# Layer 0 of a graph kernel: the counted block's Y one turn later, in a row with the gathered block's, and the gathered tiles spread between the counting chunks

### Which function is being tuned?

```python
# N = 12500 nodes, E = 412500 edges sorted by dst, D = 64, R = 65 relations
h = relu(layernorm(x))
# layer 0: aggregation with out- and in-degree norms
h_src = h * clip(out_deg, 1) ** -0.5
agg = segment_sum(h_src[src], dst)
x = x + agg * clip(in_deg, 1) ** -0.5
h = relu(layernorm(x))
# layers 1 and 2: relational convolutions
for l in range(2):
    # mean over (dst, relation) of h[src], then times W[l][relation]; the kernel
    # computes Y = h @ [W[l][0..64], root, res_W] per node first and gathers rows of Y
    conv = sum_r mean_r(h[src]) @ W[l][r] + h @ root[l] + bias[l]
    h = relu(conv) + relu(h @ res_W[l] + res_b[l])
out = x + h
```

### Which lines change?

The counted block of turn s is no longer finished in turn s. Its sums are read from PSUM, normalised and turned while turn s+1 counts, and its Y runs in turn s+1, directly ahead of the Y of that turn's gathered block; `hT` gets a second half for it. The apply becomes the last piece of a turn. Groups 0 and 1 are added in thirds after chunks 1 to 6, group 2 between the two Ys. The roots and the copies of `hT` are placed between ScalarE's read-backs. VectorE makes the next turn's first four chunks of one-hot matrices, and all its gathered one-hot matrices, at the end of the turn. After the last turn one Y is left over. The order of the stores does not change.

```diff
-                def both(i, u, gathers):
-                    s = i * 2 + u
-                    if gathers:
-                        add_group(s, u, 0, i)
+                def apply_with_y(m, ys, more, tiles_of=None):
+
+                    parts, at = len(ys) * YC, 0
+                    pe.wait_ge(hist_by_act, m * EVICTS + EVICTS - 2)
+                    for n, v in ys:
+                        pe.wait_ge(hT_ready[0], n + 1)
+                        for c in range(YC):
+                            transform_chunk(0, n, c, v)
+                            at += 1
+                            if tiles_of and at == parts // 2:
+                                add_tiles(*tiles_of)
+                    pe.wait_ge(hist_by_act, m * EVICTS + EVICTS)
...
+                    apply_counts(m)
+
+                THIRDS = [(0, 4), (4, 8), (8, K)] if K > 8 else [(0, 1), (1, 2), (2, K)]
+
+                def both(s, u, half, gathers, first=False):
+                    more = gathers or Q + 1 < NH
+                    if not first:
+                        pe.wait_ge(y_read[0], s * (2 * YC) - YC + 1)
+                    count_chunk(s, 0)
                     pe.wait_ge(applied_read, s + 1)
                     turn_block(0, s, u)
-                    pe.wait_ge(y_read[0], s * 2 * YC + 1)
-                    for k in range(CHUNKS // 2):
+                    for k in range(1, CHUNKS):
                         count_chunk(s, k)
-                    if gathers:
-                        add_group(s, u, 1, i)
-                    for k in range(CHUNKS // 2, CHUNKS):
-                        count_chunk(s, k)
+                        if k == 3 and not first:
+                            pe.wait_ge(hT_ready[0], s * 2 - 1)
+                            turn_h(0, s * 2 - 1)
+                        if k == 6:
+                            if not first:
+                                pe.wait_ge(hT_ready[0], s * 2)
+                            turn_h(0, s * 2)
+                        if gathers and k <= 6:
+                            add_tiles(s, u, (k - 1) // 3, half, *THIRDS[(k - 1) % 3])
                     pe.wait_ge(block_read[0], s + 2)
-                    if gathers or Q + 1 < NH:
+                    if more:
                         turn_slots(s + 1)
-                    all_read_back(s)
-                    transform(0, s * 2)
-                    if gathers or Q + 1 < NH:
-                        pe.wait_ge(slots_read, s + 2)
-                    apply_counts(s)
-                    if gathers:
-                        add_group(s, u, 2, i)
-                    transform(0, s * 2 + 1)
+                    apply_with_y(s, ([] if first else [(s * 2 - 1, 1)]) + [(s * 2, 0)], more,
+                                 (s, u, J - 1, half, 0, K) if gathers else None)
```

ScalarE:

```diff
-                    roots0(s * 2)
                     for f in range(FILLS):
                         read_back(s, f)
-                    emit_y(0, s * 2, 0, s)
-                    roots0(s * 2 + 1)
-                    emit_y(0, s * 2 + 1, 1, s)
+                        if f == 1 and not first:
+                            spread_root(var_root(s))
+                        if f == 3:
+                            deg_root(var_root(s) + 1)
+                        if f == 5 and not first:
+                            copy_hT(0, s * 2 - 1, 1)
+                        if f == 7:
+                            spread_root(var_root(s) + 2)
+                        if f == 13:
+                            copy_hT(0, s * 2, 0)
+                    deg_root(counted_root(s))
+                    if not first:
+                        emit_y(0, s * 2 - 1, 1, s - 1, copied=True)
+                    emit_y(0, s * 2, 0, s, copied=True)
```

VectorE:

```diff
+                def both(s, par, loads, first=False, follows=True, gathers=True):
+                    root = var_root(s)
+                    if not first:
+                        take_counted(s - 1)
+                        add_to_x(s + Q, root - 1)
+                    chunk_onehots(s, par, RING)
+                    if not first:
+                        norm_x(s * 2 - 1, s + Q, root)
+                    take_gathered(s)
+                    ask_deg_root(edge_cnt[:, 2:3])
+                    chunk_onehots(s, par, RING + 1)
+                    add_to_x(s, root + 1)
+                    chunk_onehots(s, par, RING + 2)
+                    norm_x(s * 2, s, root + 2)
+                    for k in range(RING + 3, CHUNKS):
+                        chunk_onehots(s, par, k)
+                    ask_deg_root(edge_cnt[:, par:par + 1])
+                    if follows:
+                        ahead(s + 1, 1 - par, loads, gathers)
```

More of the change, by code:

```diff
@@ L87, in gnn_kernel @@
     NE = NBK + NBK % 2
-    BY_DVE = ()
-    ACT_EV, DVE_EV = 2 * FILLS - len(BY_DVE), len(BY_DVE)
+    EVICTS = 2 * FILLS
     GB = 4
@@ L394, in gnn_kernel, with var_root, counted_root @@
         Y_AFTER = ((), (0, 1), range(2, YG))
+        TURNS = Q + 1
+        def var_root(n):
+            return 4 * n + 2 if not isinstance(n, int) or n <= TURNS else 4 * TURNS + 2 + 2 * (n - TURNS)
+        def counted_root(n):
+            return var_root(n) + 3 if not isinstance(n, int) or n < TURNS else var_root(n) + 1
         def wait_alone(eng, sem, value):
@@ L863, in read_sums, with copy_hT, emit_y @@
                   .then_inc(sums_read[l], 1)
-            def copy_hT(l, s):
+            def copy_hT(l, s, v=0):
                 act.wait_ge(hT_done[l], s + 1 + 1)
-                nc.scalar.activation(hT[:, :, :].rearrange("p a n -> p (a n)"), t_ps[:, 0:2 * P], ACT.Copy)\
+                nc.scalar.activation(hT[:, v, :, :].rearrange("p a n -> p (a n)"), t_ps[:, 0:2 * P], ACT.Copy)\
                   .then_inc(hT_ready[l], 1)
-            def emit_y(l, s, u, i, parts=range(YG)):
+            def emit_y(l, s, u, i, parts=range(YG), copied=False):
                 for g in parts:
-                    if g == 0:
+                    if g == 0 and not copied:
                         copy_hT(l, s)
@@ L892, in read_back, with deg_root, spread_root @@
                             hist_ps[f % 2][half][:, 0:FC * NBK], ACT.Copy).then_inc(hist_by_act, 1)
-                def roots0(n):
-                    root_of(n * 2 + 3, col[:, 1:2], col[:, 0:1])
-                    root_of(n * 2 + 4, col[:, 2:3], mv[:, 1:2], bias=eps[:, :])
+                def deg_root(n):
+                    root_of(n, col[:, 1:2], col[:, 0:1])
+                def spread_root(n):
+                    root_of(n, col[:, 2:3], mv[:, 1:2], bias=eps[:, :])
                 act.wait_ge(agg_done[0], J)
@@ L904, in _, with act_both @@
                 turn(3, pair_i)
-                def act_both(i, u, gathers):
-                    s = i * 2 + u
-                    read_sums(0, s, 1 - u)
+                def act_both(s, par, half, gathers, first=False):
+                    read_sums(0, s, 1 - par)
                     if gathers:
                         for j in range(J):
-                            stage(0, s + 1, 1 - u, j)
-                    roots0(s * 2)
+                            stage(0, s + 1, 1 - par, j)
                     for f in range(FILLS):
@@ L914, in act_both @@
                         read_back(s, f)
-                    emit_y(0, s * 2, 0, s)
-                    roots0(s * 2 + 1)
-                    emit_y(0, s * 2 + 1, 1, s)
-                with act.Fori(0, Q // 2) as i:
-                    for u in range(2):
[L921 to L925, removed]
-                        read_back(m, f)
-                    roots0(n)
-                    emit_y(0, n, n % 2, n // 2)
+                        if f == 1 and not first:
+                            spread_root(var_root(s))
@@ new lines, in act_both @@
+                    emit_y(0, s * 2, 0, s, copied=True)
+                act_both(0, 0, 0, True, True)
+                with act.Fori(0, Q // 2 - 1) as i:
+                    for u in range(2):
+                        act_both(i * 2 + 1 + u, 1 - u, i + u, True)
+                act_both(Q - 1, 1, Q // 2 - 1, True)
+                act_both(Q, 0, Q // 2, False)
+                for m in range(Q + 1, NH + 1):
+                    n = Q + m
+                    for f in range(FILLS if m < NH else 0):
+                        read_back(m, f)
+                        if f == 1:
+                            spread_root(var_root(m))
+                        if f == 5:
+                            copy_hT(0, n, n % 2)
+                    if m < NH:
+                        deg_root(counted_root(m))
+                    else:
+                        spread_root(var_root(m))
+                        copy_hT(0, n, n % 2)
+                    emit_y(0, n, n % 2, n // 2, copied=True)
@@ L1041, in _, with turn_h, transform_chunk @@
               .then_inc(over_summed, 1)
+            def turn_h(l, s, v=0):
+                pe.wait_ge(h_ready[l], s + 1 + 1)
+                for a in range(2):
```

(157 more changed lines are left out.)

11 lines of the change are left out of this document (3 added, 8 removed).

### What did one profiled run look like?

The page is one execution under the profiler, slowest core; times in us unless marked ns, Lnnn a source line. Parts: engine busy times, 40 slices in busy tenths (PEclk is TensorE's granted clock), DMA queues, the critical chain, the costliest instruction groups (busy, mean ns, idle before and its releaser), DMA issues.

```text
span 11348.2 us, 139752 instructions
## 1 busy us (share of the span) xinstructions
PE 4905.0 (43%) x38637; PEld 3399.6 (30%) x38637; DVE 5292.3 (47%) x19849; ACT 2366.0 (21%) x5982; POOL 8190.4 (72%) x8399
## 2 busy tenths in 40 slices
PE   5567777777754444444444444322222222222222
PEld 4444444444432222222222222221222222212212
DVE  9844434444457766666677766522222222122221
ACT  6644444444421111111111111100000000000000
POOL 6666666666637777777777777677777777777777
PEclk6678787787766666666666666655555555555555
DMA  3233333333334444444444444311111111111111
GB/s 80 49 97 107 101 105 107 99 105 101 107 131 141 141 144 144 141 142 145 145 145 139 143 145 142 123 28 28 28 28 28 28 28 28 28 28 28 28 28 38
DMA packets 487912, 1012.62 MB, mean 89 GB/s; under 512 B 193284, under 2 KB 238356, under 8 KB 487284
## 3 DMA queue, kind: packets, MB, share of 16 engines
q1 hardware_dynamic: 226100, 741.76, 17.7%
q0 software_dynamic: 261760, 270.20, 13.1%
HBM read 561.79 MB, written 452.87 MB: 89 GB/s over the span
## 4 chain that ended last, share of the span: by engine, by line
POOL 53%; issue 22%; PE 10%; DVE 7%; ACT 4%; DMA 3%; DVEq 0%; POOLq 0%; SPq 0%; ACTq 0%
POOL rows L753 27%; POOL w_parts L753 26%; PE block_ps L1139 4%; PE y_ps L1059 4%; DMA y_table<-ystage 3%; ACT scr L890 2%; DVE ystage L1344 2%; PE sums_ps L1102 2%; ACT ystage L881 1%; DVE onehot L1379 1%; DVE w_room L1525 1%; ACT col L813 0%; PE y_ps L1064 0%; ACT hT L867 0%; DVE h L1486 0%
## 5 line engine op out<-in xcount | busy, mean ns | idle before, releaser
L753 POOL DMA_INDIRECT rows<-y_table,idx_st x3234 | 3053.9, 944 | 1157.2 <-issue 1157.2
L753 POOL DMA_INDIRECT w_parts<-y_table,idx_st x3212 | 3033.4, 944 | 978.8 <-issue 978.8
L753 POOL DMA_INDIRECT rows<-h_table,idx_st x1584 | 1768.1, 1116 | 857.0 <-issue 450.1
L1450 DVE TENSOR_SCALAR rr<-rr 128x64 f32<-128x64 f32 x198 | 42.5, 215 | 4255.0 <-PE block_ps L1080 4255.0
L1212 PE MATMUL sums_ps<-onehot,rows 128*64 128x64 f32 x6468 | 761.1, 316 | 2694.4 <-DMA rows<-y_table,idx_st 2694.4
L1212 PE MATMUL sums_ps<-w_parts 128*64 128x64 f32 x6424 | 753.3, 315 | 2685.4 <-DMA w_parts<-y_table,idx_st 2685.4
L857 ACT ACTIVATE idx_st<-edges 128x11 int32 (+1 forms) x735 | 143.7, 210 | 6870.4 <-PE sums_ps L1212 4417.0
L1212 PEld LDWEIGHTS sums_ps<-onehot,rows 128*64 128x64 f32 x6468 | 711.9, 225 | 2771.2 <-issue 1362.4
L1212 PEld LDWEIGHTS sums_ps<-w_parts 128*64 128x64 f32 x6424 | 707.2, 225 | 2758.9 <-issue 2290.0
L881 ACT ACTIVATE ystage<-y_ps 128x512 f32<-128x512 f32 (+1 forms) x1782 | 1000.5, 567 | 853.2 <-PE y_ps L1059 646.0
L1389 DVE TENSOR_SCALAR_CACHE_REDUCE w_raw<-edges,step_key 128x384 bf16<-128x384 f32 x1568 | 850.4, 604 | 15.6 <-DVE step_key L1369 15.6
(11 more groups left out here) (219 smaller groups left out, 7192.2 us busy)
## 6 DMA issues: line engine op xcount, KB each, us to landing
y_table<-ystage SPq DMA_DIRECT2D x396, 768.0 KB, 3.7
edges<-key_row SPq DMA_DIRECT2D x198, 832.0 KB, 6.0
y_table<-ystage SPq DMA_DIRECT2D x198, 608.0 KB, 3.4
w_raw<-key_row SPq DMA_DIRECT2D x99, 832.0 KB
rows<-y_table,idx_st POOLq DMA_INDIRECT x3234, 2.5
w_parts<-y_table,idx_st POOLq DMA_INDIRECT x3212, 2.4
rows<-h_table,idx_st POOLq DMA_INDIRECT x1584
rr<-y_table SPq DMA_DIRECT2D x198, 64.0 KB, 1.9
```

The costliest lines, as they stand in the source:

```text
L753: pool.indirect_dma_start(out=rows_of(l, u)[:, j, k, 0:D], out_offset=None, in_=table, in_offset=bass.IndirectOffsetOnAxis(ap=idx_of(l, u, ...
```

### How long did it take before?

| | |
|---|---|
| median of the runs | 11,355.74 us |
| profiled execution, its own time | 11,350.0 us |
| its span | 11,348.2 us |
| TensorE matmul busy | 4,905.0 us (43%) |
| VectorE busy | 5,292.3 us (47%) |
| ScalarE busy | 2,366.0 us (21%) |
| GpSimd busy | 8,190.4 us (72%) |
| TensorE granted clock, mean | 0.628 of full |

### What happened to the run time?

New time over old: 0.9666, so faster.

The kernel after takes 10,971.56 us (median of 8 runs, 10,966.39 to 10,980.09), the kernel before 11,351.94 us in the same comparison (11,333.81 to 11,361.77). The ratio is 0.9666, with a 95% interval of 0.9655 to 0.9676: 380 us or 3.3% faster. The profiled execution has a span of 10,971.6 us.

The account below looks back on a forecast made before the run. TensorE's serial chain with its helpers bounds layer 0; shortened to about 46 us beside GpSimd's 46.1, jitter makes 47.5. Saving 5.2 us in 48 turns, 250 us, plus some 10 elsewhere gives 11,095 us, range 11,010 to 11,220.

Parts of the forecast that it names:

- the chain of VectorE and ScalarE behind the apply: Layer 0's turn: finishing the counted block, 4.3 us, leaves the path because it runs while the next turn counts.
- the gathered tiles fit partly into the gaps of the counting: Layer 0's counting: gaps on TensorE take most of groups 0 and 1, though at clock 0.50 tiles cost twice as much.
- GpSimd's 33 gathers: Layer 0's turn on GpSimd: each gather is 1.114 us plus 0.284 of issue, so 33 need 46.1 us.
- the length of TensorE's chain after the change: Layer 0's turn: counting, two Ys, group 2, apply and turns make about 46 us, equal to GpSimd's 46.1.
- two equal chains with jitter: Layer 0's turn: TensorE and GpSimd chains of equal length disturb each other, giving about 47.5 us a turn.
- The two Ys were kept at 9.2 us each: Layer 0's turn: each Y keeps about 9.2 us, since a buffer comes free only after a store of 3.3 us.
- The counting with both groups and the turnings: Layer 0's turn on TensorE: 17.5 us for counting with both groups, plus 1 us for the turns.
- ScalarE's fixed order of roots and copies: Layer 0's counting: waits for VectorE could stretch it to 25 us, the turn to 53.5, about 11,395 us; slower had chance 0.05.
- group 2 between the Ys: Layer 0's turn: adding group 2 between the two Ys shows for about 1 us.
- The turn before: Layer 0 in the kernel before: one turn is 52.7 us, from which a saving of 5.2 us was reckoned.
- the turns behind the last gather: Layer 0's turns without gathering: some 10 us more saved, and nothing at the tail.

### Why was the prediction wrong in its size: the bounds were right, the length of TensorE's chain was not?

**The main cause.** The turn of layer 0 was set by a serial chain on TensorE and its helpers; the change shortened that chain so far that GpSimd's gathers became the bound. The turn went from 53.5 us to 46.05 us in 48 turns, and GpSimd's wait for TensorE from 246 us to 4.3 us in the same 1,800 us of trace. Fetching only 27 of the 33 tiles of a turn (which leaves layer 0's sums wrong, and serves only to make GpSimd faster) settled it: it left the kernel before at 11,371 us (ratio 1.0009) and took the kernel after from 10,972 to 10,843 us. That last run also shows TensorE's chain without GpSimd's bound, 43.2 us a turn.

**What shortened the chain.** Adding the gathered tiles in thirds between the chunks (with the turn of the block moved behind the first chunk), alone in the kernel before, saved 2.0 us a turn, 103 us in all. The rest of the change gives the other 8.2 us of the chain (51.4 to 43.2): the later finish of the counted block, with the new order on ScalarE and VectorE and the apply at the end. These were not tried apart, so how the 8.2 us divide among them is not shown. Putting the two Ys in a row is not needed: with the apply between them and fewer gathers the kernel took 10,827 us, no more than with the Ys in a row. Of the chain's 10.3 us, only 7.4 reach the time, since the turn stops at GpSimd's 46.05 us. This is why undoing the thirds in the kernel after changed nothing (10,974 us), while it cost about 100 us where fewer gathers had laid TensorE's chain bare.

**What was right.** The prediction said that the kernel gets faster, that the chain of VectorE and ScalarE behind the apply leaves the path, that the gathered tiles fit partly into the gaps of the counting, and that GpSimd's 33 gathers need 46.1 us. These hold. TensorE's wait for the normalised block, 136.4 us in 47 turns before, is gone. In one turn of the kernel before, the stretch between the apply and the second Y was 5.2 us, with group 2 in its shadow; in the kernel after with fewer gathers group 2 alone stands between the two Ys, with 1.9 us.

**The step that failed: the length of TensorE's chain after the change.** The prediction gave 11,095 us with a range down to 11,010, and 10,972 us was measured. It put TensorE's chain at 46 us, as long as GpSimd's 46.1, and added 1.4 us because two equal chains with jitter should disturb each other: 47.5 us. The runs showed a chain of 43.2 us and a turn of 46.05 us, GpSimd's own, with nothing added. That is 1.45 us x 48 = 70 us. Even with the thirds undone, where TensorE's chain is 45.1 us, the turn was 45.9 us (1,293 gathers in 1,800 us); so there was no sign of the added jitter at a distance of 1 us either. Two terms of the chain were too long:

- The two Ys were kept at 9.2 us each, with the reason that a buffer comes free only after a store of 3.3 us. In a turn in which TensorE does not wait for rows they are 7.6 us each, 3.2 us less a turn, with the same stores. Windows of one turn of the kernel before (counting, first Y, apply, the stretch before the second Y, second Y; the columns are start and end, length, busy time and instructions of TensorE, its weight loads, VectorE, ScalarE and GpSimd, granted clock, DMA share, GB/s):

```profile
1661.80:1678.60 16.80, 10.22 (x153) 7.15 (x154) 9.82 (x37) 12.16 (x32) 13.14 (x13) 0.60 0.22 53
1680.60:1690.00 9.40, 8.64 (x28) 2.78 (x29) 1.93 (x11) 4.67 (x8) 7.11 (x8) 0.73 0.44 149
1690.30:1698.60 8.30, 8.30 (x102) 8.30 (x102) 0.00 (x0) 0.33 (x1) 2.98 (x4) 1.00 0.39 127
1698.70:1703.90 5.20, 1.79 (x25) 1.31 (x23) 3.64 (x18) 0.88 (x3) 2.41 (x3) 0.89 0.07 10
1703.90:1713.30 9.40, 8.71 (x28) 2.86 (x28) 5.62 (x16) 4.67 (x8) 7.88 (x6) 0.70 0.38 138
```

  TensorE was busy for 8.64 and 8.71 of the 9.4 us, so in these two Ys it was TensorE itself that set most of the length, and not the stores. Each Y of the kernel before follows a stretch in which TensorE was busy 10.22 of 16.8 us, or 1.79 of 5.2 us, and runs at a mean granted clock of 0.73 and 0.70, that is in part at 1.2 GHz. After the change the Ys of the turn shown run at 1.00, behind a counting with 12.67 of 16.0 us busy and behind group 2 without a pause, and TensorE is busy for only 6.37 and 6.25 of their 7.8 and 7.6 us. The prediction took the durations of Y at the clock of before and blamed the stores for all of them. The page "TensorE: Matmul & The Clock Gate" of the Trainium skill, section "What's actually happening", says that the throttled state is the default and that activity releases it; the two sets of windows agree, 0.73 and 0.70 against 1.00. The matmuls of all Ys between 700 and 2,500 us say the same, before and after (count, then busy us and mean ns of one):

```profile
L1059 PE MATMUL y_ps<-w_parts,hT 128*128 128x512 bf16 x1608 | 507.5, 473 | 38.3 <-ACT hT L867 34.4
```

```profile
L1089 PE MATMUL y_ps<-w_parts,hT 128*128 128x512 bf16 x1877 | 498.9, 407 | 25.7 <-ACT scr L899 17.1
```

  With fewer gathers in the kernel after the mean is 393 ns. Which part of the change keeps the clock up was not isolated. Neither the row of Ys nor the thirds is needed for most of it: in the kernel after with fewer gathers the mean is 391 ns with the Ys parted and 390 ns with the thirds undone, while the thirds alone, in the kernel before, bring it only from 473 to 458 ns.
- The counting with both groups and the turnings was put at 18.5 us. In a turn with fewer gathers it measures 15.6 us and 0.9 us to the first Y, 2 us less. ScalarE's fixed order of roots and copies, the prediction's way to a stage of 25 us and a slower kernel, did not bite: ScalarE's waits for VectorE to ask for a root fell from 483.4 us in some 47 turns to 55.4 us in 45.

These two make 5.2 us; group 2 between the Ys took 0.9 us more than its 1 us. The rest of the distance to 43.2 us is that the turn read is shorter than the mean one, 41.9 us.

**Two smaller misses of the same sign.** The turn before was read from a single turn, 52.7 us; the mean is 53.5 us, which is 0.8 us x 48 = 38 us. And the turns behind the last gather gave 25 us, where the prediction allowed 10. The three misses, 70 + 38 + 15, add up to the 123 us between the predicted and the measured time. That they meet it so exactly is chance, as each is known to some microseconds only: the first two come to 108 us, where the span of the gathers shrank by 350 us instead of 250, which is 100.

### What carries over to other kernels?

When a change shortens one of two loops that wait for each other, the new period here was the longer of the two, and the slower loop's floor could be read from the trace of before: GpSimd's busy time plus issue gave 46.1 us, and 46.05 was measured. A stage that runs below the full clock and in which TensorE is nearly always busy is not priced by its present length: at 0.70 to 0.73 a Y took 9.4 us, at 1.00 it took 7.6 to 7.8. Take the period from a count of instructions over a long window and not from one turn; an error of 0.8 us in a turn was 38 us here. Before a part of a change is called useless, move the other bound away: undoing the thirds cost nothing that shows in the whole kernel and about 100 us once the gathers were fewer.

### What did the runs show of the hardware?

Once a turn a gather on GpSimd takes 4.3 to 5.3 us, where the median is 0.944 us. The timeline of the kernel after, GpSimd and then VectorE (start, length, what):

```profile
2441.52 0.94 POOL L762 DMA_INDIRECT rows<-h_table,idx_st  x1 [0.30 <-issue]
2442.77 5.28 POOL L762 DMA_INDIRECT rows<-h_table,idx_st  x1 [0.30 <-issue]
2448.36 0.94 POOL L762 DMA_INDIRECT rows<-h_table,idx_st  x1 [0.30 <-issue]
...
2442.81 3.94 DVE L1594 TENSOR_TENSOR w_room<-iota,rr 128x1024 bf16<-128x1024 bf16 x7
2446.67 0.56 DVE L1594 TENSOR_TENSOR nrm<-iota,rr 128x800 bf16<-128x800 bf16 x1
```

The gather starts as VectorE begins eight large bf16 compares without a pause and ends 0.8 us after the last of them. Another, of 4.33 us, starts at 2,489.26 us, 0.92 us behind the start of the next such row at 2,488.34. It is so throughout: of the 1,290 gathers between 700 and 2,500 us 39 take over 4 us, one a turn, and each of them ends 0.81 to 0.82 us behind the last compare of such a row; each of the 102 that take over 1.2 us runs beside such compares. The converse doesn't hold, as some 200 gathers of usual length overlap one too.

The page "SBUF — State Buffer" of the Trainium skill, section "SBUF: two separate sides", says that VectorE and GpSimd share a pair of ports as an exclusive lock, which a VectorE operation with two inputs in SBUF takes only against a GpSimd operation that reads SBUF. The compares have two such inputs (`iota` and `rr`), and the indexes of a gather (`idx_st`) lie in SBUF, so the trace would fit if GpSimd's reading of them is what waits; that it is, no run here shows. No run moved the compares away either, so the cause stays argued and not shown. If it holds, these waits are part of the 46.05 us that now bound the turn: 33 gathers at the median with 0.30 us of issue each would be 41.1 us, an estimate from the rows above.
